# Attention steps of a two-layer kernel: when the weight tiles are asked for, the order of the transfers in a step, and the layout of the stored values

**Trace summary.** How to read it: one execution, slowest core, us unless ns; L and a number is a source line. 1 busy time by engine, 2 the same in 40 slices (tenths; PEclk the granted TensorE clock), 3 DMA queues, 4 the chain that set the end, 5 groups by cost and what they waited for, 6 DMA issues and landing times.

```text
span 1997.4 us, 26350 instructions
## 1 busy us (share of the span) xinstructions
PE 1801.8 (90%) x8904; PEld 1631.9 (82%) x8904; DVE 1130.4 (57%) x2116; ACT 730.9 (37%) x1500; POOL 775.0 (39%) x556
## 2 busy tenths in 40 slices
PE   7999999999999999999999997787858696859598
PEld 6999999998888888899998887676858586859586
DVE  7610655664333333666666896566657575747564
ACT  4212110123333232211112475555556464646534
POOL 3224422252222220222223475455555464545434
PEclk9999999999999999999999998897979797979899
DMA  4122432356333342332323697776858586868553
GB/s 135 56 69 95 131 102 86 102 174 190 114 114 114 121 132 81 100 131 97 102 98 110 204 281 200 186 206 168 216 155 220 155 225 158 227 164 227 151 139 102
DMA packets 183840, 291.52 MB, mean 146 GB/s; under 512 B 47824, under 2 KB 146384, under 8 KB 182720
## 3 DMA queue, kind: packets, MB, share of 16 engines
q1 hardware_dynamic: 183744, 290.32, 50.4%
HBM read 193.01 MB, written 97.26 MB: 145 GB/s over the span
## 4 chain that ended last, share of the span: by engine, by line
PE 63%; DMA 10%; POOL 8%; ACT 3%; SPq 2%; DVE 2%; issue 1%; DVEq 0%; ACTq 0%; POOLq 0%
PE bank L200 60%; DMA e_raw_wo<-in_wo 10%; POOL e_p_t_low L1920 3%; POOL e_q_low L1650 2%; SPq L1622 1%; POOL e_k_low L1654 1%; PE bank L106 1%; POOL e_wo_third_low L1929 1%; POOL e_wo_second_low L1929 1%; PE bank L2292 1%; SPq L1627 1%; PE bank L186 1%; POOL e_wo_first_low L1929 1%; PE bank L2305 1%; DMA aw_weights_then_ctx_rows<-in_wk 0%
## 5 line engine op out<-in xcount | busy, mean ns | idle before, releaser
L200 PE MATMUL bank<-shared_operand_high,w_first_high 128*128 128x448 f32 (+1 forms) x768 | 279.8, 364 | 1.9 <-DVE shared_operand_low L558 1.2
L200 PE MATMUL bank<-shared_operand_low,w_first_high 128*128 128x448 f32 (+1 forms) x768 | 279.1, 363 | 0.0
L200 PE MATMUL bank<-shared_operand_high,w_first_low 128*128 128x448 f32 (+1 forms) x768 | 279.1, 363 | 0.0
L200 PE MATMUL bank<-e_p_t_high,e_v_high 128*128 128x448 f32 x192 | 86.3, 450 | 127.3 <-DVE e_p_t_low L1977 127.3
L324 POOL TENSOR_TENSOR shared_operand_low<-ctx_raw,shared_operand_high 128x768 fp32r<-128x768 f32 x64 | 119.5, 1879 | 196.5 <-ACT shared_operand_high L320 196.5
L1693 ACT ACTIVATE e_scores<-e_scores,e_least 128x375 f32<-128x375 f32 x256 | 153.6, 601 | 72.4 <-DVE e_least L1685 72.4
L1444 POOL TENSOR_TENSOR w_first_low<-aw_weights_then_ctx_rows,w_first_high 128x1024 fp32r<-128x1024 f32 x30 | 72.4, 2414 | 221.3 <-ACT w_first_high L1416 221.3
L200 PEld LDWEIGHTS bank<-e_p_t_high,e_v_high 128*128 128x128 f32 x192 | 43.9, 229 | 139.1 <-issue 135.3
L200 PEld LDWEIGHTS bank<-shared_operand_high,w_first_high 128*128 128x128 f32 x768 | 145.0, 189 | 13.1 <-POOL w_first_low L496 1.4
L200 PEld LDWEIGHTS bank<-shared_operand_high,w_first_low 128*128 128x128 f32 x768 | 145.0, 189 | 11.4
L200 PEld LDWEIGHTS bank<-shared_operand_low,w_first_high 128*128 128x128 f32 x768 | 145.1, 189 | 11.1
(11 more groups left out here) (259 smaller groups left out, 4802.4 us busy)
## 6 DMA issues: line engine op xcount, KB each, us to landing
probabilities<-q_rotated_then_x_rows SPq DMA_DIRECT2D x64, 768.0 KB, 4.2
ctx_raw<-in_ctx_t SPq DMA_DIRECT2D x64, 384.0 KB, 4.0
e_shuffled_then_xn_t<-probabilities SPq DMA_DIRECT2D x128, 192.0 KB, 4.9
e_shuffled<-probabilities SPq DMA_DIRECT2D x128, 192.0 KB, 4.9
e_raw_wo<-in_wo SPq DMA_DIRECT2D x32, 512.0 KB, 6.7
aw_weights_then_ctx_rows<-in_wq SPq DMA_DIRECT2D x30, 512.0 KB, 3.7
q_rotated<-q_rotated_then_x_rows SPq DMA_DIRECT2D x64, 224.0 KB, 1.9
e_raw_then_a<-q_rotated SPq DMA_DIRECT2D x64, 224.0 KB, 4.7
```

Of the source, the lines that this page charges most:

```text
L200: mm = pe.matmul(out, stationary[a], moving[b], start=(first and i == 0), stop=(last and i == 2))
```

**Old kernel.**

| what | before |
|---|---|
| median of three runs | 2005.52 us |
| profiled execution, its own time / its span | 1999.18 us / 1997.4 us |
| TensorE busy, share of the span | 1801.8 us, 90% |
| VectorE / ScalarE / GpSimd busy | 57% / 37% / 39% |
| DMA queue q1, share of 16 engines' span | 50.4% |
| chain that ended last: TensorE / DMA of `e_raw_wo` | 63% / 10% |
| ScalarE, waits for `e_raw_wo` in all | 216.4 us, 29 times |
| mean granted TensorE clock of the span | 0.95 |
| 1200 to 1910 us: TensorE busy, granted clock, DMA share, rate | 545.51 us, 0.87, 0.71, 188 GB/s |

**Computes.**

```python
x = x + cross_attention_0(layernorm(x), ctx)        # one head of width 1024
x = x + low_rank_ffn_0(layernorm(x))                # top 2 of 4 experts
# layer 1, the attention that the change is about
q = rope((layernorm(x) @ wq).reshape(8, 112, 32, 128))
k = rope((ctx @ wk).reshape(8, 375, 8, 128))        # 8 groups, 4 query heads share one
v = (ctx @ wv).reshape(8, 375, 8, 128)
attn = softmax(q @ k.T / sqrt(128) + mask)
x = x + (attn @ v).reshape(8, 112, 4096) @ wo
x = x + low_rank_ffn_1(layernorm(x))                # top 1 of 8 experts
```

**Patch.** It has three parts. The tiles of `wo` are asked for one step before the step that splits them, and they lie in device memory so that each is one block with 4 KB in a row for a partition (before, four pieces of 1 KB). In a step on SyncE `carry_in` (with the wait for the store of the same step) now comes before the loads of queries, keys and values, which it followed. The values lie in device memory by group and batch: a load takes 1536 bytes in a row for a partition (before, three pieces of 512 bytes), and a store writes four pieces of 512 bytes for a partition (before, one of 2 KB).

```diff
-    v_dram = nc.dram_tensor("v_rows", (KEY_TILES, BATCH, P, DIM), F32, kind="Internal").ap()
+    v_dram = nc.dram_tensor("v_rows", (GROUPS, BATCH, P, KEY_TILES, P), F32, kind="Internal").ap()
...
             def store_v(p):
                 sp.wait_ge(v_read, 6 * b + p + 3)
                 kt, h = divmod(p, 2)
-                sp.dma_start(k.v_dram[kt, b, :, h * 512:(h + 1) * 512],
-                             v_out[:, p % 2]).then_inc(v_stored[p % 2], 16)
+                sp.dma_start(k.v_dram[4 * h:4 * h + 4, b, :, kt, :].rearrange("g p d -> p g d"),
+                             v_out[:, p % 2].rearrange("p (g d) -> p g d", d=P)).then_inc(v_stored[p % 2], 16)
...
     def load_v(self, sp, s, b, g):
         if s >= 2:
             sp.wait_ge(self.v_low, s - 1)
-        sp.dma_start(self.raw_v[:, b % 2], self.k.v_dram[:, b, :, P * g:P * (g + 1)].rearrange(
-            "c p d -> p c d")).then_inc(self.v_in[b % 2], 16)
+        sp.dma_start(self.raw_v[:, b % 2], self.k.v_dram[g, b]).then_inc(self.v_in[b % 2], 16)
...
-            sp.dma_start(raw_wo[:, b % 2], k.wo1[g, :, :, b * 256:(b + 1) * 256]).then_inc(wo_in[b % 2], 16)
+            sp.dma_start(raw_wo[:, b % 2], k.wo1[g, b]).then_inc(wo_in[b % 2], 16)
...
             if s + 2 < STEPS:
                 first.carry_out(sp, s + 2)
+            if 1 <= s <= FILLED:
+                last_heads.store(sp, s - 1)
+            if s + 2 < STEPS:
+                first.carry_in(sp, s + 2)
             if s + 6 < STEPS:
                 first.load_qk(sp, s + 6, (u + 6) % 8, g + (u + 6) // 8)
             if s + 2 < STEPS:
...
             if g == 0 and u in (4, 5):
                 load_wo(u - 2, 0)
-            if g > 0 and u < 4:
-                load_wo(u, g)
-            if 1 <= s <= FILLED:
-                last_heads.store(sp, s - 1)
-            if s + 2 < STEPS:
-                first.carry_in(sp, s + 2)
+            if g > 0 and u < 3:
+                load_wo(u + 1, g)
+            if g + 1 < GROUPS and u == BATCH - 1:
+                load_wo(0, g + 1)
...
-    wo = np.asarray(L1_xattn_wo).reshape(GROUPS, PER_GROUP, P, DIM).transpose(0, 2, 1, 3)
+    wo = np.asarray(L1_xattn_wo).reshape(GROUPS, PER_GROUP, P, 4, 256).transpose(0, 3, 2, 1, 4)
```

**Outcome.** Change in run time: -7.5%.

| what | before | after |
|---|---|---|
| median, runs of the same session | 2008.37 us (2002.15 to 2014.31) | 1857.05 us (1855.51 to 1857.65) |
| ratio, 95% interval | | 0.9246 [0.9214, 0.9277] |
| profiled span | 1997.4 us | 1855.8 us |
| ScalarE, waits for the weight tile in all | 216.4 us, 29 times | 1.2 us, 2 times |
| one group of 8 steps, mean of groups 1 to 6 | 104.1 us | 82.2 us |

What follows compares the result with a forecast made beforehand. The prediction took TensorE (70 us a group) or the DMA engines (73.7 us) as the limit and estimated 74 us. Seven groups gain 162 us, the first perhaps 6 more: 2005 - 168 = 1837 us, range 1812 to 1872.

Steps and rivals of the forecast that it cites:

- The tile's wait goes nearly whole: In the attention phase, tiles asked for a step earlier get some 9 us, so ScalarE's 216.4 us of waiting nearly vanish.
- The splits themselves fit into a step: In attention steps with a weight tile the splits stay, and ScalarE's 7.76 us of work fits.
- TensorE's floor is 8 x 8.75 = 70 us a group: TensorE needs 8.75 us in each of a group's 8 attention steps; at this floor the kernel takes about 1810 us.
- A group takes 97.2 us now: Time of one attention group before the change, taken as (1847.4 - 1166.7) / 7 = 97.2 us.
- 74 us a group after: Estimated attention group time after the change, near the DMA engines' 73.7 us; seven groups gain 162 us.
- The first group gains perhaps 6 us more: In the first attention group tiles came late by less, so it adds perhaps 6 us to the gain.
- A chain of landings makes the kernel slower, 13.5 us a step, unlikely: Read back and loads on SyncE's queue chain three landings of about 4.5 us: about 2080 us; chance of slower 0.02.
- The stores of values in shorter pieces cost nothing: The values' stores fall in a phase where TensorE never idles, so they cost nothing.

**Why the prediction was right in its direction, and which terms missed.**

The main cause of the gain: each weight tile was asked for in the same step in which ScalarE splits it, and ScalarE, GpSimd and TensorE stood still until it landed. Asking one step ahead and nothing else took the kernel to 1781.08 us, 0.8885 of the time before; the whole change measured 0.9246 (1857.05 us). It would have been more but for the second part of the change. Reading the blocks back ahead of the loads costs 4.1% of the kernel before: with that order alone put back it took 1770.23 us, 0.8834. The layouts bring 0.5% (old order) to 1.0% (new order).

Point by point:

- *The tile's wait goes nearly whole.* Right. ScalarE's wait for the tile went from 216.4 us to 1.2 us. With the tiles asked for early and nothing else changed, 10.9 of 196.8 us were left in groups 1 to 6; with the new layouts besides, 1.1.
- *The splits themselves fit into a step.* Right. With tiles early and the old order, TensorE is busy for all of 421.60 us in six groups, splits included.
- *TensorE's floor is 8 x 8.75 = 70 us a group.* Right: 70.3 us in that kernel. The forecast's time at this floor, about 1810 us, was 40 us too high, for the reason in the next point.
- *A group takes 97.2 us now.* Wrong, a slip in counting. The two starts that were subtracted lie 53 steps apart, since in the first group the tile's split sits three steps later; dividing by 7 groups made it 97.2 where 104.1 us is right. Seven groups: the gain was undersized by 7 x 6.9 = 48 us.
- *74 us a group after.* Wrong, and the step that failed in substance: 82.2 us. The estimate went by the time of the DMA engines, 73.7 us a group (its terms, 4 x 8.3 and 4 x 10.1, make 73.6), and for the new order it only added up how long SyncE is occupied in a step (8.0 us with the read back in front of the loads) and found that it fits. It did not follow what the order does to a load's landing. In the changed kernel the load of the queries is issued 6.4 us after the store of the blocks, where it had followed it by 0.4 us, and lands 4.6 us later; ScalarE waits 148.3 us for it in 48 steps, 3.1 us in each. This undersized the time after by 7 x 8.2 = 57 us. The order itself costs more, 82.2 - 70.3 = 11.9 us a group: 3.7 us of it were covered by the forecast's 74 lying above the 70.3 us that the kernel takes with the order put back.
- *The first group gains perhaps 6 us more.* Wrong in the whole change, where it takes 4.9 us longer (108.4 against 103.5 us). With the order of the read back put back it takes 97.7 us, 5.8 us less, so this term too was spoilt by the order.
- *The slips nearly cancel.* The forecast gain was 168 us and the measured one 151 us; 168 + 48 - 57 - 11 = 148. The time lies inside the range by luck as much as by the argument.
- *A chain of landings makes the kernel slower, 13.5 us a step, unlikely.* The mechanism is real and was in the forecast as its strongest way to the other side; its size and its condition were off. The chain holds two landings (4.4 and 4.6 us), one issue of four read backs and 8 us on ScalarE and VectorE, and one lap covers two steps, so it makes 9.5 us a step (10.5 in a lap with tiles), not 13.5. With late tiles the same order does make the kernel slower: 2128.79 us against 2004.15 in one run.
- *The stores of values in shorter pieces cost nothing.* Right. A store took 2.5 us to land instead of 2.3 and its issue 0.37 us instead of 0.33 (medians), but ScalarE's copies that fill their buffer run from 462.2 to 821.4 us before and from 462.2 to 821.5 us after.

The idle time had a second price that the forecast took in without naming it, by counting with a step at full clock. In six groups before the change TensorE was busy for 481.27 us at a granted clock of 0.86; in the kernel that never lets it idle the same products take 421.60 us at 1.00 (2.4 GHz). Of the 33.8 us a group between those two, 23.9 us are idle time and 9.9 us are longer busy time, which the lower clock is enough to account for (0.14 x 481.27 / 6 = 11.2 us, an estimate). The changed kernel, at 0.98 with 51.7 us of gaps, is still busy for 3.3 us a group longer, of which its clock makes about 1.5 (0.02 x 441.29 / 6, an estimate). The rest stays open: with the loads of queries and keys alone put first, TensorE was busy for 430.46 us at 1.00, in the six groups 8.9 us longer than without gaps.

The Trainium skill, page "DMA: Bandwidth & Descriptors", section "Rules for kernel authors", says to issue a transfer early, do compute, and wait on its semaphore late. The traces agree on both halves: the tile issued a step earlier, with nothing else changed, cost 10.9 us of waiting in six groups instead of 196.8, and SyncE's wait for the store, moved from behind the loads to in front of them, cost 4.1%. The same page, section "Two DMAs through the same engine are not ordered", says that a transfer which reads what an earlier one wrote has to be issued after waiting for the earlier one's completion; so as long as the blocks pass through device memory the wait cannot go, and only what stands behind it is to be chosen. No run here leaves the wait out.

Whether values or weight tiles hold the remaining half of the loss when queries and keys alone are issued early stays open. ScalarE waited longer for the values (34.5 us, tiles 13 us), but on the chain that ended last in the six groups the tiles' landings take 14.0% and the values' 3.9%. Neither was moved alone.

**What to carry to other kernels.**

When one engine issues all transfers, a wait in its program delays every transfer behind it; so before moving a transfer with its wait forward, list the transfers it passes and ask for each how much later it will land and whether its reader will then stand waiting, not only whether the issuing engine still has time. In this kernel it paid to put the issues that do not need the wait first, and the wait with its dependent read last. And when a change has several parts, time them apart: here one part gave 11%, another took 4% back, and the sum still looked like a success.

**What the runs showed of the hardware.**

- A DMA share near 1 did not mean that the rate was at its end. In a tile-less step of the kernel before, the share was 0.95 at 250 GB/s; with the tiles asked for early alone it was 1.01 over six groups at 275 GB/s, and with the new layouts besides 0.99 at 281 GB/s, without one wait of TensorE. The rate rose by 12% from the first to the last, the share by 4%. The Trainium skill, page "Perfetto Trace Analysis", section "Identifying the Most-Contended Engine", calls the occupancy of the 16 engines misleading and points to the utilization of the memory bandwidth instead; these rows agree.
- Three times fewer pieces for the values and four times fewer for the tiles lowered the DMA engines' busy time from 72.4 to 69.6 us a group (1.01 x 71.7 and 0.99 x 70.3), about 3 us, at unchanged bytes. The shares are rounded, which leaves 0.4 us open in each.
- The granted clock fell with TensorE's idle time. In groups 1 to 6 of the kernels tried here it was 1.00 with 0, 4.8 and 21.1 us of idle time, 0.98 with 44.4 and 51.7, 0.97 with 57.5, 0.86 with 143.2 and 0.82 with 237.3.
